# Two images a core of agent attention and a filtered activation: window loads, next image's agents and start-up order moved

**Profile.** One profiled execution on the slowest core, in us unless ns is written; L12 is line 12 of the kernel. 1 busy time (PEld: TensorE's weight loads), 2 busy tenths in 40 slices (PEclk: granted clock), 3 DMA queues, 4 the chain that ended last, 5 costly groups with the idle time before them and its releaser, 6 DMA issues.

```text
span 552.9 us, 7797 instructions; the slowest of 8 cores (544.9 to 552.9 us)
## 1 busy us (share of the span) xinstructions
PE 484.2 (88%) x2667; PEld 417.5 (75%) x2667; DVE 329.6 (60%) x722; ACT 227.8 (41%) x398; POOL 193.9 (35%) x312
## 2 busy tenths in 40 slices
PE   0399959897999998869977999988899999899996
PEld 0255959887588886758966999987758888689996
DVE  5662547896532366739755365889463152777774
ACT  0421523284320034536672353347343002687673
POOL 8320153566042021683546004466406002242210
PEclk9989978999999999869998599999999999999999
DMA  8640882000110236836954110000010004647842
GB/s 209 195 160 16 255 259 79 2 0 7 47 27 6 76 89 177 249 89 156 287 150 125 52 40 1 0 1 1 23 44 15 5 1 142 175 132 206 211 137 76
DMA packets 43221, 54.19 MB, mean 98 GB/s; under 512 B 8969, under 2 KB 30757, under 8 KB 43183
## 3 DMA queue, kind: packets, MB, share of 16 engines
q1 hardware_dynamic: 34143, 38.16, 23.6%
q0 software_dynamic: 3840, 7.07, 5.1%
q10 hardware_dynamic: 5200, 8.48, 5.1%
HBM read 40.29 MB, written 11.72 MB: 94 GB/s over the span
## 4 chain that ended last, share of the span: by engine, by line
PE 59%; DVE 15%; DMA 9%; POOL 8%; issue 4%; ACT 3%; SPq 2%; POOLq 0%; ACTq 0%; DVEq 0%
PE psum L1679 57%; DMA reg_a<-in_w2T 4%; POOL reg_y L771 2%; DMA agent_scratch<-reg_m 2%; DMA xin<-in_x 2%; DVE reg_f_r L1563 1%; DVE reg_f_r L449 1%; DVE reg_a_r L1481 1%; PE psum L1880 1%; ACT reg_a L903 1%; SPq L490 1%; DVE reg_a L1421 1%; DVE reg_m_r L1481 1%; POOL reg_m L755 1%; POOL reg_y L769 1%
## 5 line engine op out<-in xcount | busy, mean ns | idle before, releaser
L1563 DVE TENSOR_TENSOR reg_f_r<-reg_a,reg_f_r 117x512 fp32r<-117x512 f32 x90 | 65.0, 724 | 55.4 <-ACT reg_f_r L903 54.9
L490 POOL DMA_DIRECT2D reg_a<-grid_scratch x60 | 35.6, 594 | 140.5 <-DVE reg_f_r L1563 71.2
L1114 ACT ACTIVATE reg_y<-psum 128x512 f32<-128x512 f32 x90 | 53.7, 597 | 70.3 <-PE psum L1679 70.3
L1679 PEld LDWEIGHTS psum<-op_dn,reg_y 128*128 128x128 f32 x512 | 70.7, 201 | 6.1 <-DVE reg_y L1598 0.2
L903 ACT ACTIVATE reg_f_r<-reg_a 117x512 fp32r<-117x512 f32 (+1 forms) x102 | 63.5, 624 | 23.2 <-DMA reg_a<-grid_scratch 15.7
L1679 PE MATMUL psum<-reg_f_r,op_up 119*128 119x512 f32 x192 | 63.9, 443 | 9.7 <-DVE reg_f_r L1563 9.2
L1679 PE MATMUL psum<-op_dn,reg_y 128*128 128x117 f32 (+5 forms) x512 | 69.9, 281 | 0.0
L1679 PE MATMUL psum<-reg_a_r,reg_f_r 128*128 128x392 f32 x264 | 65.5, 348 | 4.2 <-DVE reg_a_r L1481 2.8
L1679 PEld LDWEIGHTS psum<-reg_a_r,reg_f_r 128*128 128x128 f32 x264 | 48.8, 192 | 5.6 <-issue 4.4
L799 POOL TENSOR_TENSOR reg_a<-reg_a 128x512 f32<-128x512 f32 x16 | 24.3, 1537 | 67.2 <-ACT reg_a L903 67.2
L1679 PEld LDWEIGHTS psum<-reg_f_r,op_up 119*128 119x128 f32 x192 | 33.2, 200 | 17.0 <-DVE reg_f_r L1563 9.5
(11 more groups left out here) (204 smaller groups left out, 972.0 us busy)
## 6 DMA issues: line engine op xcount, KB each, us to landing
reg_a<-grid_scratch SPq DMA_DIRECT2D x86, 117.0 KB
reg_a<-grid_scratch POOLq DMA_DIRECT2D x42, 117.0 KB, 3.4
xin<-in_x SPq DMA_DIRECT2D x8, 512.0 KB, 6.0
reg_a<-in_x_turned SPq DMA_DIRECT2D x4, 1024.0 KB, 8.5
grid_scratch<-reg_a SPq DMA_DIRECT2D x32, 128.0 KB, 2.9
out<-x SPq DMA_DIRECT2D x16, 256.0 KB
reg_a<-grid_scratch SPq DMA_DIRECT2D x34, 110.0 KB
reg_a<-grid_scratch POOLq DMA_DIRECT2D x18, 110.0 KB, 3.4
```

Source lines behind the costliest of these rows:

```text
L490: eng.dma_start(raw[0:rows * cols_, g % RAW, CELL * j:CELL * j + CELL], bass.AP(tensor=grid_dram.tensor, offset=cell(pair, k0, l0), ap=ste ...
L1114: act.activation(ypt[:, s % RING, :], psum[:, 6 + s % 2, :], ACT.Prelu, alpha=SLOPE).then_inc(leaky_ready, 1)
L1563: dve.tensor_tensor(win_lo[0:WIN_N, s % 2, :], raw[0:WIN_N, (STEPS * b + s) % RAW, :], win_hi[0:WIN_N, s % 2, :].bitcast(F32), ALU.subtrac ...
L1679: return pe.matmul(out_, lhsT, rhs, start=start, stop=stop, **kw)
```

**Timings so far.**

| what | before |
|---|---|
| median of the runs | 553.76 us |
| the profiled execution, its own time | 554.67 us |
| its span on the slowest core (core 6) | 552.9 us (cores: 544.9 to 552.9) |
| mean granted clock of TensorE, core 6 | 0.956 of full speed |
| busy TensorE / VectorE / ScalarE / GpSimd | 88% / 60% / 41% / 35% |
| from 205 to 253 us (first image's steps): TensorE busy, granted clock | 38.00 of 48 us, 0.86 |
| from 253 to 300 us | 39.30 of 47 us, 0.99 |
| from 300 to 347 us | 46.41 of 47 us, 0.83 |
| from 497 to 553 us (second image's steps) | 51.47 of 56 us, 0.99 |
| TensorE's waits for VectorE's window split, 205 to 325 us | 8.3 us in 10 waits, longest 2.2 |
| in the chain that ended last: store of the next image's mixed sums (at 272.49 us) | 8.71 us |

**Computes.**

```python
# layer 0: x (16, 512, 32, 32), group norm, then attention through 49 agents per head
x = x + _L0_conv_ref(_gn(x), ...)
    q, k, v = x_flat @ q_w.T, x_flat @ kv_w.T          # 1024 tokens, 8 heads of 64
    a = _adaptive_avg_pool(x, 7)                       # 7 x 7 region sums over area
    a = relu(batchnorm(depthwise3x3(mixed(a))))        # mixed: (49, 512) read as (512, 7, 7)
    a = conv1x1(a, pw_w) + pw_b                        # the agents
    agg = softmax(a @ k.T * scale) @ v
    enh = softmax(q @ a.T * scale) @ agg
    x_out = enh @ proj_w.T + proj_b
    out = relu(x_out @ enh1_w.T + enh1_b) @ enh2_w.T + enh2_b + x_out
# layer 1: group norm, upsample by 2 (12 taps), bias, leaky relu, clip, filter and downsample by 2
x = x + _L1_conv_ref(_gn(x), bias, up_filter, down_filter)
```

**Change tried.** Eight things move. (1) GpSimd issues the second window of every step, SyncE only the first. (2) The normalization of the fourth channel tile for the second half of an image's steps goes from GpSimd to VectorE, and the turns behind it one step later. (3) The next image's region sums are done for two channel tiles at a time, all regions of one height in one instruction, and start at step 0 instead of 3; its statistics, sums, mixing, convolution, pointwise product and turn stand 2 to 8 steps earlier. (4) The last two tiles of the next image are loaded after the windows of steps 7 and 8, and the next image's turned input comes in eight transfers of 256 KB in place of two of 1 MB, after the bounce of the mixed sums. (5) The agents' bounce is moved from behind the steps into step 41 of SyncE's program. (6) The windows of steps 0 and 1 are issued before the last two blocks are stored. (7) At the start, the split of w2T is done at token tiles 3 and 4 on ScalarE (1 and 2 before), and on GpSimd between the query tiles. (8) The border writes come after the second half of the turned input.

```diff
-LAST_BN_AT, STAT1_AT, NORM1_AT, X2N_AT, TURN1_AT = 1, 2, 3, 9, 10
+LAST_BN_AT, STAT1_AT, NORM1_AT, X2N_AT, TURN1_AT = 1, 2, 3, (9, 10), 11
-STORE1_AT = (19, 20, 22, 23)
+STORE1_AT, EARLY = (20, 21, 23, 24), 2
-def on_pool(s):
-    return s % 3 != 2
...
-PW_LOAD_AT, XT_LOAD_AT, OUT_AT, MIX_OUT_AT = RAW + 2, (26, 31), (27, 36), 32
+PW_LOAD_AT, X_LOAD_AT, XT_LOAD_AT, OUT_AT, MIX_OUT_AT, PW_OUT_AT = RAW + 2, (7, 8), 29, (27, 37), 27, 41
+W2_AT = (3, 4)
-ROWS_AT, BN_AT = (4, 5, 6, 7, 14, 17, 18), (9, 10, 13, 14)
-STAT_AT, NORM_AT, XN_AT = 15, 16, (26, 28, 30, 32)
-COLS_AT = {17: (0, 1), 18: (2, 3), 19: (4, 5), 20: (6,)}
-POOLED_AT, MIX_AT, CONV_AT, PW_AT, TURN_AT = 22, 24, 28, 36, 43
-NEXT_ROWS_AT = {3: (0,), 4: (1,), 6: (2,), 7: (3,), 9: (4,), 10: (5,), 12: (6,)}
+BN_AT = (5, 6, 7, 8)
+STAT_AT, NORM_AT, XN_AT = 9, 10, (26, 28, 30, 32)
+COLS_AT = {12: (0, 1), 13: (2, 3), 14: (4, 5), 15: (6,)}
+POOLED_AT, MIX_AT, CONV_AT, PW_AT, TURN_AT = 16, 19, 24, 32, 41
+NEXT_ROWS_AT = {0: (0, 1), 4: (2, 3)}
...
                 load_window(sp, b, s, 0, raw_load)
-                if not on_pool(s):
-                    load_window(sp, b, s, 1, raw_load)
...
-            clear_borders()
             sp.wait_ge(w_split, 2)
-            load_xT(0, 1)
+            load_xT(0, range(NT // 2, NT))
+            clear_borders()
...
-                for q in range(BLOCKS):
-                    store_block(b, 0, q)
-                for s in range(RAW):
+                store_block(b, 0, 0)
+                store_block(b, 0, 1)
+                for s in range(STEPS):
                     load_windows(b, s)
-                if ahead:
-                    load_x(b + 1, (2, 3))
...
+                    if s == EARLY - 1:
+                        store_block(b, 0, 2)
+                        store_block(b, 0, 3)
...
+                    if s in X_LOAD_AT:
+                        load_x(b + 1, (2 + X_LOAD_AT.index(s),))
...
-                    if s in XT_LOAD_AT:
-                        sp.wait_ge(block_stored[BLOCKS - 1], 32 * (2 * b + 2))
-                        load_xT(b + 1, XT_LOAD_AT.index(s))
+                    if 0 <= s - XT_LOAD_AT < NT:
+                        if s == XT_LOAD_AT:
+                            sp.wait_ge(block_stored[BLOCKS - 1], 32 * (2 * b + 2))
+                        load_xT(b + 1, range(s - XT_LOAD_AT, s - XT_LOAD_AT + 1))
                     if s == MIX_OUT_AT:
                         mix_bounce(b + 1)
-                if ahead:
-                    agent_bounce(b + 1)
+                    if s == PW_OUT_AT:
+                        agent_bounce(b + 1)
...
+            def next_rows(ts):
+                plane = xin[:, ts].rearrange("p t (h w) -> p t h w", h=H)
+                for first in range(2):
+                    step = WIN[first + 2][0] - WIN[first][0]
+                    regions = range(first, POOL, 2)
+                    sums = rowsum[:, ts, first:POOL:2, :]
+                    near = [plane[:, :, r:r + step * (len(regions) - 1) + 1:step, :] for r in range(*WIN[first])]
+                    link(pool.tensor_tensor(sums, near[0], near[1], ALU.add))
+                    for rows in near[2:-1]:
+                        link(pool.tensor_tensor(sums, sums, rows, ALU.add))
+                    pool.tensor_tensor(sums, sums, near[-1], ALU.add).then_inc(rows_ready, 1)
...
-                if b == 0:
-                    for half in range(2):
+                for n in range(NT - 1):
+                    q_norm(n)
+                    if b == 0 and n in (1, 2):
+                        half = n - 1
                         ks = slice(CT // 2 * half, CT // 2 * half + CT // 2)
                         pool.wait_ge(w_high, half + 1)
                         pool.tensor_tensor(flat(w_2T_hl[:, 1, ks]), ..., ALU.subtract).then_inc(w_split, 1)
-                for n in range(NT - 1):
-                    q_norm(n)
-                    if 2 <= n < 2 + NT - CT:
-                        x_center(CT - 2 + n)
+                    if 3 <= n < 6:
+                        x_center(n + 1)
+                    if n == 5:
+                        x_center(NT - 1)
...
-                    if step < STEPS and on_pool(step):
+                    if step < STEPS:
                         ring_free(pool, b, step)
                         load_window(pool, b, step, 1, raw_load_pool)
...
-                    if s == X2N_AT:
-                        ...
-                            pool.tensor_scalar(to, of, rstd[1][:, 3:4], shift[1][:, 3:4], ALU.mult, ALU.add).then_inc(x2n_ready[2], 1)
...
-                    if b == 0 and n in (1, 2):
+                    if b == 0 and n in W2_AT:
                         act.wait_ge(w2_load, 16)
...
+                    if s in X2N_AT:
+                        if s == X2N_AT[0]:
+                            dve.wait_ge(norm1_ready, 2 * b + 2)
+                            dve.wait_ge(turn_made, 2 * BLOCKS * b + BLOCKS)
+                        x2_norm(3, X2N_AT.index(s))
...
                     if pair or q >= 2:
                         pe.wait_ge(turn_ready, k - 1)
+                        if ahead and (pair, q) == (1, 0):
+                            pe.wait_ge(gs_read[0], b + 2)
```

More of the change, by code:

```diff
@@ L128 @@
 RAW = 7
-LAST_BN_AT, STAT1_AT, NORM1_AT, X2N_AT, TURN1_AT = 1, 2, 3, 9, 10
+LAST_BN_AT, STAT1_AT, NORM1_AT, X2N_AT, TURN1_AT = 1, 2, 3, (9, 10), 11
 TURN0_AT = {(5, 3): (0, 1), (6, 1): (2, 3)}
-STORE1_AT = (19, 20, 22, 23)
+STORE1_AT, EARLY = (20, 21, 23, 24), 2
 LEAD = 8
-def on_pool(s):
-    return s % 3 != 2
-def raw_loads(g, pool):
-    steps = [k % STEPS for k in range(g % RAW, g + 1, RAW)]
-    return sum(on_pool(s) if pool else 2 - on_pool(s) for s in steps)
-PW_LOAD_AT, XT_LOAD_AT, OUT_AT, MIX_OUT_AT = RAW + 2, (26, 31), (27, 36), 32
+PW_LOAD_AT, X_LOAD_AT, XT_LOAD_AT, OUT_AT, MIX_OUT_AT, PW_OUT_AT = RAW + 2, (7, 8), 29, (27, 37), 27, 41
+W2_AT = (3, 4)
 RSQRT_PARTS = 12
 NORM_PARTS, NORM_GAPS = RSQRT_PARTS + 4, 3
-ROWS_AT, BN_AT = (4, 5, 6, 7, 14, 17, 18), (9, 10, 13, 14)
-STAT_AT, NORM_AT, XN_AT = 15, 16, (26, 28, 30, 32)
-COLS_AT = {17: (0, 1), 18: (2, 3), 19: (4, 5), 20: (6,)}
-POOLED_AT, MIX_AT, CONV_AT, PW_AT, TURN_AT = 22, 24, 28, 36, 43
-NEXT_ROWS_AT = {3: (0,), 4: (1,), 6: (2,), 7: (3,), 9: (4,), 10: (5,), 12: (6,)}
+BN_AT = (5, 6, 7, 8)
[3 more added lines that the diff above has]
+NEXT_ROWS_AT = {0: (0, 1), 4: (2, 3)}
 TAP_STEPS = 5
@@ L387, in build @@
         border_zeroed = sem("border_zeroed")
-        x2n_ready = [sem("x2n_ready_act"), sem("x2n_ready_dve"), sem("x2n_ready_pool")]
+        x2n_ready = [sem("x2n_ready_act"), sem("x2n_ready_dve")]
         turn_made, turn_ready = sem("turn_made"), sem("turn_ready")
@@ L572, in _, with load_xT @@
             agent_bounce(0, first=True)
-            def load_xT(i, half):
-                ns = slice(NT // 2 * half, NT // 2 * half + NT // 2)
-                sp.dma_start(xT[:, ns, :], x_turned[i, ns].rearrange("n p c -> p n c")).then_inc(xT_loaded[half], 16)
+            def load_xT(i, tiles_):
+                ns = slice(tiles_[0], tiles_[-1] + 1)
+                sp.dma_start(xT[:, ns, :], x_turned[i, ns].rearrange("n p c -> p n c"))\
+                    .then_inc(xT_loaded[tiles_[0] // (NT // 2)], 16)
             sp.wait_ge(pe_p1, CT)
-            load_xT(0, 0)
+            load_xT(0, range(NT // 2))
             sp.wait_ge(bias_split, 1)
@@ L590, in _ @@
             sp.dma_start(strip_dn_dram, strip_dn_made).then_inc(strip_stored, 16)
+            sp.wait_ge(w_split, 2)
+            load_xT(0, range(NT // 2, NT))
             clear_borders()
-            sp.wait_ge(w_split, 2)
-            load_xT(0, 1)
             def image(b, ahead):
@@ L636, in image @@
                     load_x(b + 1, (0, 1))
-                for q in range(BLOCKS):
-                    store_block(b, 0, q)
-                for s in range(RAW):
+                store_block(b, 0, 0)
+                store_block(b, 0, 1)
+                for s in range(STEPS):
                     load_windows(b, s)
-                if ahead:
-                    load_x(b + 1, (2, 3))
-                for s in range(RAW, STEPS):
-                    load_windows(b, s)
+                    if s == EARLY - 1:
+                        store_block(b, 0, 2)
+                        store_block(b, 0, 3)
                     if s in STORE1_AT:
@@ L797, in x_center @@
                     pool.wait_ge(means_ready, b + 1)
-                    pool.wait_ge(xT_loaded[n // (NT // 2)], 16 * (b + 1))
+                    pool.wait_ge(xT_loaded[n // (NT // 2)], 16 * (1 + b * NT // 2))
                     pool.tensor_tensor(xT[:, n, :], xT[:, n, :], means, ALU.subtract).then_inc(xT_ready, 1)
@@ L881, in image @@
                     if s in NEXT_ROWS_AT:
[L882 to L888, removed]
+                        ts = NEXT_ROWS_AT[s]
+                        pool.wait_ge(x2_ready, NT * b + NT)
+                        for t in ts:
```

(21 more changed lines are left out.)

**Forecast.** TensorE was taken to bound the kernel; its gaps summed as -7.5 (start) - 12.0 (first image's steps) - 1.0 (early windows) + 1.5 (window waits) = -19.0, so 534.8 us, 8 times in 10 between 524 and 546.

**After the run.** The kernel now needs 3.2% less time.

The changed kernel takes 535.82 us (median of four runs, 533.95 to 541.39); the kernel before took 554.93 us beside it. The ratio is 0.9675, with a 95% interval from 0.9609 to 0.9741: 19.1 us less by the medians. A second timing on another chip gave 537.99 us and 0.971 (0.9642 to 0.9778).

What follows compares the result with a forecast made beforehand.

Steps and rivals of the forecast that it cites:

- 7.5 us at the start: Before the first image: the 6.54 us TensorE wait and 3.0 us of slow matmuls go, 2.0 comes back.
- 12.0 in the first image's steps: TensorE's waits for GpSimd: 5.0 us from the first, 2.0 from slow clock behind it, 5.0 from the second.
- 1.0 at the hand-overs into the steps: Windows issued before the last two blocks save 0.5 us in each image.
- 1.5 for new window waits: GpSimd issues a load in every step, also while it sums and convolves, adding 1.5 us of window waits.
- The 2.0 us given back: At the start, the turned input's second half lands later and in-order GpSimd holds the fourth query tile: 2.0 us lost.
- a 5.61 us wait and 2.0 us of slow clock: First image's steps: normalization moves from GpSimd to VectorE, counted 5.0 us for the wait, 2.0 for slow clock behind it.
- Half of the 10 us at the pointwise product: First image's steps: half of the 10 us from TensorE's second wait, for GpSimd's convolution, goes: 5.0 us.
- The second reason: For the 5.0 us at the pointwise product: the convolution's input no longer queues behind a 1 MB load.
- The first reason: For the 5.0 us at the pointwise product: convolution starts five steps earlier, though matmuls needing it come four earlier.

**Why the prediction was right, and where its terms were not.**

The forecast was 534.8 us, by gaps in TensorE's work that the change closes: 7.5 us at the start, 12.0 in the first image's steps, 1.0 at the hand-overs into the steps, less 1.5 for new window waits. Measured were 535.82 and 537.99 us. **The main cause is the one that was argued: TensorE's waits for other engines in two places went off its path.** The start accounts for 4.4 us of the time (the kernel before with that part alone: 548.89 us beside 553.28), the first image's steps for 9.4 us (109.2 to 99.8, medians over the cores), where a wait of 5.61 us for GpSimd is gone and one of 3.21 us fell to 1.27. Which part brought how much of these 9.4 us is shown for little of it: undoing the move of the normalization gives back 1.4 us of the stage, the turned input in 1 MB transfers 0.9. The rest lies with parts that no run took alone, the wider and earlier region sums above all.

The sum was nearer than its terms. All stages together gave 14.3 us on the median core, where 19.0 were forecast; the time of the slowest core fell by 19.1 us in the first timing and by 15.5 in the second. That the first came within 1.0 us of the forecast is in part luck.

- *The start frees 6.54 us of waiting and 3.0 us of slow matmuls, and gives 2.0 back.* Right for the gain: the wait for the second weight's load vanished, and the 24 matmuls behind it took 4.31 us instead of 7.30. The size was off: 7.5 was forecast, 4.4 measured. The 6.54 us had been read on the slowest core, which had the longest such wait; the other seven had 4.2 to 6.1, and the stage shrank by 5.2 us in the median. The 2.0 us given back had the right size by luck: 1.8 to 2.3 us came back as waits for query tiles, but 1.8 of it not because GpSimd stood for the turned input, as the forecast said. GpSimd was late because VectorE was: a product of 392 columns took VectorE 2.74 us, 0.55 otherwise, beside GpSimd's subtraction for that weight (2.83 us), which the change had put between the query tiles. GpSimd's stand for the turned input (3.27 us) comes after these waits and can account for the last 0.5 us at most, on three cores. This is read from the order of the instructions; no run moved the subtraction alone.
- *The normalization on VectorE removes a 5.61 us wait and 2.0 us of slow clock.* The wait was gone, and undoing the move cost (542.94 us, ratio 0.9821). But that GpSimd is late because of this piece tells only part of it. With the normalization back on GpSimd, TensorE no longer waited for GpSimd at all: the region sums, wider and earlier, were already done. What came back was a 2.41 us wait for VectorE, whose instruction was held while GpSimd's ran. GpSimd was late in the kernel before because it had first stood 6.85 us for the next image's tiles and had then to do four region sums ahead of the normalization. So the sums' new place and form, with the turns one step later, are enough to remove the wait for GpSimd; whether the move alone would do it was not tried. What the move adds to them is that it avoids the 2.41 us wait for VectorE.
- *Half of the 10 us at the pointwise product goes, because the convolution starts five steps earlier and its input no longer queues behind 1 MB.* The second reason holds: the store of the mixed sums fell from 8.71 to 4.01 us, and with the turned input again in 1 MB transfers it took 8.97 and the kernel 544.84 us. The first reason has no support, and its count was off: the convolution stands four steps earlier, like the product that waits for it, and only the mixing ahead of it five. With the whole timetable of before put back into the changed kernel the stage took 99.0 us instead of 99.7 and the kernel 540.10, within its noise. Mixing and product had moved together, 12 steps apart before and 13 after. The wait itself fell from 3.21 to 1.27 us; the slow matmuls behind it stayed (1.63 us a step's three, against 0.94), so on the slowest core less than the 5.0 us forecast was gained there.
- *A GpSimd load in every step costs 1.5 us.* The waits for windows did not grow: 5.5 us in the median of the cores against 6.3, with the shorter bounce in between. With the loads shared again the stage was 3.3 us shorter and the time the same (537.32 us), so a cost of this size is neither shown nor excluded.
- *The early windows save 0.5 us in each image.* The hand-overs into the steps got 0.9 and 0.8 us shorter; no run had the early windows alone.
- *Nothing was forecast for the second image's steps;* they took 2.2 us more (76.9 to 79.1). TensorE waits hardly longer there in total (2.0 to 3.0 us on a core before, 2.6 to 3.1 after), but the longest wait is 1.5 to 1.6 us on every core, behind ScalarE's two normalizations, where it was 0.7 to 1.1, and on five of eight cores slow matmuls follow, where none did before. The three cores without them took 77.4 to 77.5 us, the other five 79.1 to 84.1. The kernels with the normalization, the loads, the turned input or the timetable put back all have this, the kernel before with the start alone has not. So it comes from what is left, such as the turns one step later or the early windows; neither was tried alone.

**What to carry to other kernels.**

A wait on the critical engine is worth its length plus the slow matmuls behind it, but its length should be read on all cores before it goes into a sum: the slowest core shows the extreme. A transfer that blocks the issuing engine until it lands should not stand behind a large one: here the store that had 1 MB issued ahead of it took 8.71 us and 4.01 without, and undoing the smaller and later transfers cost 7 to 9 us of the slowest core's time (544.84 us against 535.82 and 537.99). Work moved to an engine with time to spare can still hold another one up, as GpSimd held VectorE at the start and, where it kept the normalization, in the steps. And of pieces moved together, only undoing one at a time tells which one paid: here the timetable, a large part of the edit, could be put back without a loss that the runs can show.

**What the hardware showed beside.**

VectorE was held by GpSimd for whole instructions. With the normalization back on GpSimd, a product of one column, 0.16 us otherwise, took 2.40 us while GpSimd's two normalizations of 512 columns ran (2.42 us). The same is seen in the changed kernel, in VectorE's timeline during GpSimd's region sums (until 225.3 us) and after them:

```profile
222.22 0.55 DVE L1177 TENSOR_TENSOR small<-small 128x2 f32<-128x2 f32 x1
...
226.92 0.15 DVE L1177 TENSOR_TENSOR small<-small 128x2 f32<-128x2 f32 x1
```

At the start it cost TensorE time: VectorE's product of 392 columns took 2.74 us beside GpSimd's subtraction of 1024 columns (2.83 us) and 0.55 us after it.

The Trainium skill, page "SBUF — State Buffer", section "SBUF: two separate sides", says that VectorE and GpSimd share a pair of ports that the one which starts first holds for its whole instruction while the other fully blocks, on VectorE's side among others an instruction with two inputs in SBUF. This trace agrees in kind: the three held instructions named here have two such inputs, and the 2.40 us one ended with GpSimd's. But it was held across two of GpSimd's instructions, where the page speaks of one. So work on an idle GpSimd wasn't free for a VectorE that is on the path.

In the second image's steps TensorE's clock fell behind waits of 1.3 to 1.6 us, but not behind each. In the kernel before no core had a slow step there, with 2.0 to 3.0 us of waits in pieces of at most 1.1. In the changed kernel cores 0 and 4 waited 1.34 and 1.51 us at the third window, and three slow steps followed on each (on core 4 a granted clock of 0.50 from 454.5 to 463 us, the lower level, 1.2 GHz). The other six waited 0.9, 0.2 and 1.5 to 1.6 us at the same places; three of them had slow matmuls behind the last wait, about a step's worth, and three had none. So the lengths of the waits alone do not tell where the clock falls.
